# Query and key weights in four pieces instead of two, and four early banks emptied before the first of them is split

## The chip, the cores and the metric

The kernel runs on all 8 cores of one Trainium2 chip. Each core computes one of the 8 sequences of the batch and needs nothing from the others. The metric is the time of the slowest core in microseconds (us).

## The reference

One decoder layer with three sublayers, each followed by a layer norm, on `x` of 8 x 512 tokens x 256 channels:

```
# 1: causal linear attention, 16 heads of 64, gated
qkv = (x @ w_qkv).reshape(b, t, 3, H, D); gate = sigmoid(x @ w_gate)
q = elu(q) + 1; k = elu(k) + 1
kv = cumsum(k[..., None, :] * v[..., :, None]); k_cum = cumsum(k)
out = einsum(q, kv) / (einsum(q, k_cum) + 1e-6) * gate
x = layernorm(x + out @ w_out)
# 2: cross-attention to ctx, 16 heads of 16, softmax
x = layernorm(x + softmax(qh @ kh.T / 4) @ vh @ W_o + b_o)
# 3: spectral layer: fft, complex matrix, ifft
x = layernorm(x + real(ifft(fft(x) @ w)) + bias)
```

## The kernel before

Each core has five engines with a program of their own, tied together by semaphores: TensorE (PE) multiplies, ScalarE (ACT) and VectorE (DVE) empty PSUM banks and prepare operands, GpSimd (POOL) does some side work, SyncE (SP) issues most of the DMAs in a fixed written order.

A product in full precision is made from three matmuls: each operand is split into a high part (`_hi`) and the rest (`_lo`). For a weight, `load` (SP) brings the raw values of a "piece" into a landing area; ACT's `split` (L841 in the trace) copies them rounded into `_hi`; DVE's `split` (L1026) writes raw minus `_hi` into `_lo`. The counters `w_hi_done` and `w_lo_done` count finished pieces, so all pieces are split in the order of their numbers: CTX0, KEY, CTX1, VALUE, XT, VG0, QK0, VG1, VG2, VG3, OUT0, QK1, OUT1, QO. VG is values and gates of four heads (512 KB), QK is queries and keys of eight heads (1 MB), XT is `x` transposed.

The front of the program, in PE's order: keys of the context into the banks S0 and S1; values of the context into OA and OB; `values_gate` for four token tiles of head group 0, in turn into T0, T1, T0, T1; `project_qk(0, side)` of head pair 0 into PJ0 and PJ1; `values_gate` for two tiles of group 1; then the loop over eight head pairs, which starts with `pair_scores(0)` (L506). PE's `claim(bank)` waits until the bank's last content was taken. The six early tiles are the list `EARLY`; `FIRST_PAIR_AT` is 4, the place of the first pair between them.

ACT's part in the front: after the splits it empties S0 (`first_of_keys(0)`, L869 and L870), then in the loop over `EARLY` T0 (`values_gate`, L853 and L854), S1, T1, splits VG1, empties T0 and T1 again, and at the fifth tile does `elu(0)` and `elu(1)` (L846, L847) from PJ0 and PJ1. DVE splits, adds the value bias to OA and OB (L1131), then finishes the elu (L1032), which frees PJ0 and PJ1. `pair_scores(p)` waits for that.

In the pair loop, `SPLIT_IN` says at the end of which pair ACT splits further pieces; DVE does the same pieces one pair later. In the loop SP also moves the split context keys into a stack of rows (12 DMAs, L293) once the last query/key piece is split, since the stack takes the place where that piece landed.

Of the kernel before, what the change touches and what calls it, by code (L numbers as in the profile page):

```python
# [1 line left out]

# [2 lines left out]

# [7 lines left out]

# [4 lines left out]


# [3 lines left out]


def decoder_kernel(nc, x, x_turned, ctx_turned, w_kv, w_vg, w_qk, w_out, w_qo, qk_bias, b_v, b_o, w_spec_in, f_bias,
                   consts, dft, out):

# [13 lines left out]

    with ExitStack() as stack:
        def sb(name, shape, dt=F32):  # L50
            return stack.enter_context(nc.sbuf_tensor(name, shape, dt))

        def sem(name):
            return stack.enter_context(nc.semaphore(name))


# [3 lines left out]

        WK, WV, WQ, WO = range(4)
        wx_hi, wx_lo = (sb(n, [P, 4, NC, C], F32R) for n in ("wx_hi", "wx_lo"))

        mix_hi, mix_lo = (sb(n, [P, NC, C], F32R) for n in ("mix_hi", "mix_lo"))

# [5 lines left out]

        qk_col, bqs_col = sb("qk_col", [P, 2, NC]), sb("bqs_col", [P, NC])
        bk_col, bq_col = qk_col[:, 0], qk_col[:, 1]


        land = sb("land", [P, NT, C])

        xw = sb("xw", [P, NT, C])

# [5 lines left out]

# [11 lines left out]


# [3 lines left out]

# [5 lines left out]

        def three_parts():
            return take(3 * T // 2, BF16).rearrange("p (k t) -> p k t", k=3)  # L110


# [4 lines left out]


        raw_late = arena[:, at[0] - 2 * T:at[0]]
        raw_ctx = xw[:].rearrange("p t c -> p (t c)")  # L120
        at[0] = at_tail
# [3 lines left out]

# [9 lines left out]

# [4 lines left out]

# [7 lines left out]

# [3 lines left out]

# [40 lines left out]

        CTX0, KEY, CTX1, VALUE, XT, VG0, QK0, VG1, VG2, VG3, OUT0, QK1, OUT1, QO = range(14)  # L200

        def k_tiles(r, k=NC):
            return r.rearrange("p (k c) -> p k c", k=k)

        def pair_of(r):
            return r.rearrange("p (w k c) -> p w k c", w=2, k=NC)

        def eight_heads(a, n):
            return a.rearrange("p k (s c) -> p k s c", s=2)[:, :, :, n * 512:(n + 1) * 512]

        def queries_keys(r):
            return r.rearrange("p (k s c) -> p k s c", k=NC, s=2)

# [7 lines left out]
            QK0: (eight_heads(wqk_hi[:], 0), eight_heads(wqk_lo[:], 0), queries_keys(raw[:, 2048:4096]), w_qk[0]),  # L221
# [4 lines left out]
            QK1: (eight_heads(wqk_hi[:], 1), eight_heads(wqk_lo[:], 1), queries_keys(keys_area[:, 2048:4096]), w_qk[1]),  # L226
# [4 lines left out]

        SPLIT_IN = {0: (VG2, VG3), 1: (OUT0, QK1), 3: (OUT1,), 4: (QO,)}
        raw_landed = [sem(f"raw_landed_{n}") for n in pieces]

        EARLY = [(0, t) for t in range(NT)] + [(1, t) for t in range(2)]
        FIRST_PAIR_AT = 4

        def values_in(p):  # L240
            return [(p // 2 + 1, 2 * (p % 2) + i) for i in range(2)] if 1 <= p < 6 else []

# [7 lines left out]

        TURN_ATT, PROJECT_ATT, NORM_ATT, TURN_X2, TURN_FIRST = 22, 23, 24, 28, 30
        TURN_BANKS = [S1, PJ1]

# [3 lines left out]

        X1_BANKS = [[T0, T1], [OB, T0]]

        def unit(i):

            u, rest = divmod(i, 2 * H)
            return u, rest // 2, 2 * u + rest % 2

        block = stack.enter_context(nc.Block())  # L270

        @block.sync
        def _(sp):
            def load(n):
                sp.dma_start(pieces[n][2], pieces[n][3]).then_inc(raw_landed[n], 16)

# [3 lines left out]

            for n in (CTX0, KEY, CTX1, VALUE, XT, VG0, QK0, VG1):
                load(n)
            sp.dma_start(ident_mask[:], consts).then_inc(ident_landed, 16)
            load(VG2)

            wait_split(CTX1)
            load(VG3)
            load(QK1)
            sp.dma_start(land[:], x).then_inc(x_landed, 16)

            def stack_term(n, parts, part, dst, landed):

                sp.dma_start(dst[n * HD:(n + 1) * HD], parts[:, part]  # L293
                             ).then_inc(landed, 16)


# [4 lines left out]

            wait_split(QK1)
# [10 lines left out]

            def stack_queries(u, m):
                ts = slice(u * HALF, (u + 1) * HALF)

                sp.wait_ge(q_first_ready, 2 * u + m + 1)
                for n, (_key_part, part) in enumerate(TERMS):
                    if n == FIRST_TERMS:
                        sp.wait_ge(q_part_ready[u], m + 1)  # L320
                    stack_term(n, parts_q[m][:, :, ts], part, qs[:, 8 * m:8 * m + 8, ts], queries_stacked[u][m])

# [7 lines left out]

# [7 lines left out]
            for u in range(2):  # L338

                sp.wait_ge(normed_by_act, 3 + u)  # L340
                if u == 1:

                    sp.wait_ge(out_ready, 1)
                sp.dma_start(out[:, 2 * u:2 * u + 2, :], xw[:, 2 * u:2 * u + 2, :]
                             ).then_inc(stored, 16)
            sp.wait_ge(stored, 32)

        @block.gpsimd
        def _(pool):
            own = [0]  # L350

            def after(ins):

                own[0] += 1
                ins.then_inc(pool_done, 1)
                pool.wait_ge(pool_done, own[0])

# [4 lines left out]

# [3 lines left out]

# [7 lines left out]

            pool.wait_ge(w_lo_done, QK1 + 1)
            pool.memset(ks[STACK:STACK + 2], 1.0).then_inc(filled, 1)  # L378
            pool.wait_ge(filled, 7)

# [7 lines left out]

# [4 lines left out]

# [4 lines left out]

        @block.tensor
        def _(pe):  # L400
            uses = dict.fromkeys(BANKS, 0)

            def claim(bank):

                if uses[bank]:
                    pe.wait_ge(evacuated[bank], uses[bank])
                uses[bank] += 1

            def evacuated_last(*banks):

                for bank in banks:
                    pe.wait_ge(evacuated[bank], uses[bank])

# [5 lines left out]

            def turn(src, bank, u, c):  # L420

# [4 lines left out]

# [6 lines left out]

            def project_half(banks, w, u):

# [12 lines left out]

            def add_bias(sums, bias):

# [3 lines left out]

# [4 lines left out]

# [3 lines left out]

            def add_tile(bank, a, w, u, c, start):

# [5 lines left out]

# [6 lines left out]

# [3 lines left out]

            def weight(n):
                return wx_hi[:, n], wx_lo[:, n]

# [4 lines left out]

# [7 lines left out]

# [11 lines left out]

# [4 lines left out]

            def contributions(p):

# [8 lines left out]

# [6 lines left out]

# [4 lines left out]

# [11 lines left out]


# [13 lines left out]

# [10 lines left out]

            COS, SIN, NCOS = range(3)

            def spectrum(s, f):

# [9 lines left out]


            for p in range(PAIRS):
# [4 lines left out]

                if not last_pair:
                    pe.wait_ge(w_lo_done, (QK0, QK1)[(p + 1) // 4] + 1)
# [17 lines left out]

# [16 lines left out]

            def mix_matrix(s, tab):

# [9 lines left out]


            spectrum(1, 1)
            mix_matrix(0, COS)


            for u in range(2):

# [7 lines left out]

            pe.sem_inc(residual_free, 1)

            mix_matrix(1, SIN).then_inc(mix_full, 1)

            last_units = {}

# [3 lines left out]

# [9 lines left out]

            def max_rows(grp):

# [7 lines left out]

# [5 lines left out]

            probs_use, sums_use = {}, {}

# [12 lines left out]

            def weigh(n):
                grp, kt = STEPS[n]

# [9 lines left out]

            def turn_back(grp):

# [5 lines left out]


            turned = {}

# [4 lines left out]

            def add_turned(sums, i, w, u, c):

# [6 lines left out]

                    last.then_inc(full_dve[bank], 1)

# [3 lines left out]

            def begin_attention(u):

# [3 lines left out]

# [4 lines left out]

# [6 lines left out]

# [9 lines left out]

# [17 lines left out]

# [9 lines left out]

            pe.wait_ge(mix_lo_done, 1)
            mix(0)

# [6 lines left out]

        @block.scalar
        def _(act):
            seen = dict.fromkeys([*full_act, "variance", "scale"], 0)

# [3 lines left out]

# [3 lines left out]

# [3 lines left out]

# [3 lines left out]

            def elu(side):

# [3 lines left out]

            def values_gate(g, t, banks):

# [5 lines left out]

# [4 lines left out]

            act.dma_start(qk_col[:], qk_bias).then_inc(cols_landed, 16)
            for n in range(CTX0, BELOW_PAIRS):
                split(n)

# [6 lines left out]

# [3 lines left out]

            act.wait_ge(filled, 6)
            for n, (g, t) in enumerate(EARLY):
                if n == 1:
                    first_of_keys(1)  # L880
                if n == 2:
                    split(VG1)
                if n == FIRST_PAIR_AT:

                    act.wait_ge(w_lo_done, BELOW_PAIRS)
                    for side in range(2):
                        elu(side)
# [12 lines left out]

            def root(halves):

# [4 lines left out]

            def norm(tiles, sums):

# [7 lines left out]

            def spectrum_part(s):

# [3 lines left out]

# [5 lines left out]

# [10 lines left out]

# [10 lines left out]

            act.activation(rs_e[:], eps_col[:], ACT.Exp)

            def max_rows(i):

# [4 lines left out]

# [3 lines left out]

# [3 lines left out]

# [18 lines left out]

# [8 lines left out]

# [4 lines left out]

            def after(ins):

# [3 lines left out]

# [3 lines left out]

# [4 lines left out]

# [6 lines left out]

# [4 lines left out]

# [5 lines left out]

            def sum_states():

# [12 lines left out]

# [7 lines left out]

            def gated(half, p, bank, at0):

# [10 lines left out]

# [4 lines left out]

            def norm_statistics(halves, sums, rooted):

# [16 lines left out]

            def scales(halves, rooted):

# [24 lines left out]

# [3 lines left out]

# [9 lines left out]

# [40 lines left out]

# [8 lines left out]

# [7 lines left out]

# [8 lines left out]

# [18 lines left out]

# [60 lines left out]
```

## Time and profile before

| what | value |
|---|---|
| median of 3 runs | 229.72 us (229.05 to 230.07) |
| span of the profiled execution, slowest core (core 6) | 228.7 us |
| spans of the eight cores | 223.2 to 228.7 us |
| PE busy | 199.8 us (87%) |
| DVE, ACT, POOL busy | 146.2, 110.6, 28.3 us |

The span runs from a core's first instruction to its last. No other time of the profiled execution itself is listed; the 1.0 us between its longest span and the median of the runs is what lies around the span together with the scatter of the runs. PE is the busiest engine by far. A row of a timeline gives start, duration, engine, line, operation and, in square brackets, idle time before it and what ended it.

### The profile page before, as it was taken

The numbers are of one execution on the slowest core, as the hardware profiler recorded it, in microseconds if no ns is written. First come the engines' busy times: TensorE is split into PE (matmuls) and PEld (weight loads), VectorE is DVE, ScalarE is ACT, GpSimd is POOL, SyncE is SP. The second block draws the span as 40 slices with busy tenths as digits, with TensorE's granted clock in tenths as the row PEclk, the third lists the DMA queues.
The fourth block names the chain that finished last, engine by engine and source line by source line (L and its number), as shares of the span: only waits on it lengthen the run. The fifth ranks groups of instructions, "written<-read, shape, count | busy, mean of one in ns | idle before, by whom it ended". The sixth has DMA issues, their size and how long they took to land.

```text
span 228.7 us, 3757 instructions; the slowest of 8 cores (223.2 to 228.7 us)
## 1 busy us (share of the span) xinstructions
PE 199.8 (87%) x1436; PEld 142.5 (62%) x1436; DVE 146.2 (64%) x347; ACT 110.6 (48%) x218; POOL 28.3 (12%) x28
## 2 busy tenths in 40 slices
PE   0790699999999999999999988589999999999960
PEld 0580577978797878878989967114444444746750
DVE  1520544889797476676766365699898988362284
ACT  3513944656513544252401347303767677597333
POOL 8300750000047000000000002800000000000000
PEclk9997589999999999999999999855999999999999
DMA  4999921000059902005000002302200000000002
GB/s 148 289 111 269 346 57 44 1 3 1 0 142 127 101 3 73 19 3 229 0 4 0 0 0 58 83 1 70 72 0 1 4 4 5 1 0 3 0 0 92
DMA packets 8481, 13.51 MB, mean 59 GB/s; under 512 B 1168, under 2 KB 5968, under 8 KB 8208
## 3 DMA queue, kind: packets, MB, share of 16 engines
q1 hardware_dynamic: 8192, 13.01, 21.5%
q0 software_dynamic: 128, 0.26, 2.0%
q8 instruction: 11, 0.18, 0.3%
q14 instruction: 6, 0.05, 0.1%
q10 hardware_dynamic: 144, 0.00, 0.0%
HBM read 9.57 MB, written 0.52 MB: 44 GB/s over the span
## 4 chain that ended last, share of the span: by engine, by line
PE 70%; DVE 12%; DMA 9%; SPq 2%; ACT 2%; issue 2%; ACTq 1%; DVEq 0%
PE ps_PJ L416 18%; PE ps_OA L721 8%; DMA arena<-in_w_qk 8%; PE ps_T L708 5%; PE ps_S L679 4%; PE ps_T L416 4%; PE ps_S L506 4%; DVE rowmax L1183 3%; PE ps_OB L546 3%; PE ps_OA L546 3%; PE ps_PJ L585 2%; PE ps_PJ L708 2%; PE ps_S L416 2%; DVE state L1045 2%; PE ps_PJ L679 2%
## 5 line engine op out<-in xcount | busy, mean ns | idle before, releaser
L1183 DVE TENSOR_REDUCE rowmax<-ps_S 128x1 f32<-128x512 f32 x43 | 28.3, 685 | 5.8 <-PE ps_S L679 5.2
L975 ACT ACTIVATE arena<-ps_T 128x512 f32<-128x512 f32 x43 | 24.8, 595 | 9.4 <-PE ps_T L708 9.3
L679 PE MATMUL ps_S<-keys_area,arena 96*128 96x512 bf16 x43 | 19.1, 451 | 3.8 <-DMA arena<-arena 2.6
L721 PE MATMUL ps_OA<-arena,v 128*32 128x256 f32 x256 | 20.4, 391 | 0.2 <-ACT arena L967 0.2
L708 PE MATMUL ps_T<-arena,keys_area 98*128 98x256 bf16 x86 | 16.8, 284 | 0.0
L846 ACT ACTIVATE arena<-ps_PJ 128x512 f32<-128x512 f32 x16 | 9.6, 598 | 14.0 <-PE ps_PJ L416 14.0
L1032 DVE SCALAR_TENSOR_TENSOR arena<-arena 128x512 f32<-128x512 f32 x16 | 11.1, 692 | 7.1 <-ACT arena L847 6.9
L1183 DVE TENSOR_REDUCE rowmax<-ps_PJ 128x1 f32<-128x512 f32 x21 | 14.4, 686 | 1.3 <-PE ps_PJ L679 0.8
L975 ACT ACTIVATE arena<-ps_PJ 128x512 f32<-128x512 f32 x21 | 12.5, 596 | 3.5 <-PE ps_PJ L708 3.5
L416 PE MATMUL ps_PJ<-ta_hi,wqk_hi 128*128 128x512 f32 x32 | 14.1, 442 | 0.0
L859 ACT ACTIVATE arena<-ps_T 128x384 f32<-128x384 f32 x8 | 3.9, 493 | 18.6 <-PE ps_T L513 18.6
L416 PE MATMUL ps_T<-wvg_hi,ta_hi 128*128 128x512 f32 x12 | 5.8, 486 | 7.7 <-ACT gates L854 7.7
L416 PE MATMUL ps_PJ<-ta_hi,wqk_lo 128*128 128x512 f32 x32 | 12.6, 394 | 0.0
L416 PE MATMUL ps_PJ<-ta_lo,wqk_hi 128*128 128x512 f32 x32 | 12.6, 393 | 0.0
L708 PEld LDWEIGHTS ps_T<-arena,keys_area 98*128 98x128 bf16 x86 | 7.7, 101 | 7.6 <-issue 5.8
L1053 DVE TENSOR_TENSOR arena<-ps_S,ident_mask 128x512 f32<-128x512 f32 x16 | 10.3, 684 | 3.2 <-PE ps_S L506 3.2
L378 POOL MEMSET keys_area<- 2x8192 bf16 x1 | 6.9, 6919 | 33.8 <-DVE wqk_lo L1026 33.8
L721 PEld LDWEIGHTS ps_OA<-arena,v 128*32 128x32 f32 x256 | 5.1, 107 | 9.5 <-issue 8.2
L679 PEld LDWEIGHTS ps_S<-keys_area,arena 96*128 96x128 bf16 x43 | 4.3, 102 | 9.9 <-DVE rowmax L1183 5.9
L853 ACT ACTIVATE v<-ps_PJ 128x256 f32<-128x256 f32 x10 | 3.8, 385 | 13.5 <-PE ps_PJ L416 13.5
L416 PE MATMUL ps_PJ<-wvg_hi,ta_hi 128*128 128x512 f32 x20 | 8.7, 435 | 1.7 <-DVE arena L1032 1.7
L384 POOL TENSOR_TENSOR gates<-gates,arena 128x256 f32<-128x256 f32 x2 | 1.3, 668 | 68.7 <-ACT gates L937 68.5
(228 smaller groups left out, 510.3 us busy)
## 6 DMA issues: line engine op xcount, KB each, us to landing
keys_area<-arena SPq DMA_DIRECT2D x12, 128.0 KB, 5.5
arena<-arena SPq DMA_DIRECT2D x24, 64.0 KB, 2.5
arena<-in_w_qk SPq DMA_DIRECT2D x1, 1024.0 KB, 17.3
keys_area<-in_w_vg SPq DMA_DIRECT2D x2, 512.0 KB, 18.5
keys_area<-in_w_qk SPq DMA_DIRECT2D x1, 1024.0 KB, 19.7
arena<-in_w_out SPq DMA_DIRECT2D x2, 512.0 KB, 3.8
arena<-in_dft SPq DMA_DIRECT2D x1, 768.0 KB, 4.9
xw<-in_ctx_turned SPq DMA_DIRECT2D x2, 256.0 KB, 4.2
```

What stands on the lines that cost most here:

```text
L378: pool.memset(ks[STACK:STACK + 2], 1.0).then_inc(filled, 1)
L416: last = pe.matmul(out, lhs[i], rhs[j], start=start and n == 0, stop=stop and n == 2, skip_group_check=True)
L506: last = pe.matmul(ps[SB[h]][:, ch], k1[hd, p % 2, ch], q1[hd, p % 2, ch], start=True, stop=True)
L546: last = pe.matmul(o[:, h * V1:(h + 1) * V1], sT[:, h, ch], v1[:, (p // 2) % 2, c, 2 * (p % 2) + h, :], start=(c == 0 and h == 0), stop=Tr ...
L679: pe.matmul(ps[bank][:], qs[0:STACK, h, t * P:(t + 1) * P], ks[0:STACK, h, :], start=True, stop=True).then_inc(full_dve[bank], 1)
L708: last = pe.matmul(ps[bank][:, e * HALF:(e + 1) * HALF], ks[0:STACK + 2, h, kt * P:(kt + 1) * P], qs[0:STACK + 2, h, u * HALF:(u + 1) * HA ...
L721: last = pe.matmul(ps[OA][32 * j:32 * j + 32, 0:HALF], v2[:, kt, 4 * (grp % 4) + j, :], probs[:, n % 2, j, :], start=(kt == 0), stop=(kt = ...
L846: act.activation(e_part[:, side, :], ps[PJ[side]][:], ACT.Exp)
L975: act.activation(probs[:, n % 2, 2 * jj:2 * jj + 2, :], ps[bank][:].rearrange("p (h t) -> p h t", h=2), ACT.Exp).then_inc(evacuated[bank], 1)
L1032: dve.scalar_tensor_tensor(dst, e_part[:, side, :], 1.0, r_part[:, side, :], ALU.min, ALU.add).then_inc(evacuated[PJ[side]], 1)
L1053: dve.tensor_tensor(sT[:, h, :].rearrange("p (c t) -> p c t", c=NT), ps[SB[h]][:].rearrange("p (c t) -> p c t", c=NT), causal.unsqueeze(1) ...
L1183: dve.tensor_reduce(dst, ps[bank][:], X, ALU.max).then_inc(evacuated[bank], 1)
```

## The change

The query/key weights come in four pieces of four heads each (512 KB): QK0 and QK1 are loaded in the front, QK2 and QK3 later. The order of the pieces is now CTX0, KEY, CTX1, VALUE, XT, VG0, QK0, VG1, QK1, VG2, VG3, OUT0, QK2, QK3, OUT1, QO. QK1 lands in `land`, so the load of `x` into `land` waits for QK1's split. QK3 is split a pair later than QK2. ACT splits QK0 inside the loop over the early tiles, at the third of them, and QK1 at the fifth, ahead of the elu.

```diff
-CTX0, KEY, CTX1, VALUE, XT, VG0, QK0, VG1, VG2, VG3, OUT0, QK1, OUT1, QO = range(14)
+CTX0, KEY, CTX1, VALUE, XT, VG0, QK0, VG1, QK1, VG2, VG3, OUT0, QK2, QK3, OUT1, QO = range(16)
-    QK0: (eight_heads(wqk_hi[:], 0), eight_heads(wqk_lo[:], 0), queries_keys(raw[:, 2048:4096]), w_qk[0]),
+    QK0: (four_heads(wqk_hi[:], 0), four_heads(wqk_lo[:], 0), queries_keys(raw[:, 2048:3072]), w_qk[0]),
+    QK1: (four_heads(wqk_hi[:], 1), four_heads(wqk_lo[:], 1), queries_keys(raw_land), w_qk[1]),
-SPLIT_IN = {0: (VG2, VG3), 1: (OUT0, QK1), 3: (OUT1,), 4: (QO,)}
+SPLIT_IN = {0: (VG2, VG3), 1: (OUT0, QK2), 2: (QK3,), 3: (OUT1,), 4: (QO,)}
 # SP
-for n in (CTX0, KEY, CTX1, VALUE, XT, VG0, QK0, VG1):
+for n in (CTX0, KEY, CTX1, VALUE, XT, VG0, QK0, VG1, QK1):
     load(n)
...
 load(VG3)
-load(QK1)
+load(QK2)
+load(QK3)
+wait_split(QK1)
 sp.dma_start(land[:], x).then_inc(x_landed, 16)
...
-wait_split(QK1)
+wait_split(QK3)
 # PE
-pe.wait_ge(w_lo_done, (QK0, QK1)[(p + 1) // 4] + 1)
+pe.wait_ge(w_lo_done, QK[(p + 1) // 2] + 1)
 # ACT
-for n in range(CTX0, BELOW_PAIRS):
+for n in range(CTX0, QK0):
     split(n)
...
     if n == 2:
+        split(QK0)
+    if n == 3:
         split(VG1)
     if n == FIRST_PAIR_AT:
         act.wait_ge(w_lo_done, BELOW_PAIRS)
+        split(QK1)
         for side in range(2):
             elu(side)
     values_gate(g, t, TB)
 # DVE
 split(VG1)
+split(QK1)
```

ACT's order in the front, from the split of VG0 to the emptying of PJ0 and PJ1, before the change (a row is line, operation, what it writes and reads, and its shape; `arena<-ps_S` empties S0 or S1, `v<-ps_T` and `gates<-ps_T` empty T0 or T1):

```order
L841 ACTIVATE wvg_hi<-arena 128x2x512
L841 ACTIVATE wqk_hi<-arena 128x4x512
L869 ACTIVATE arena<-ps_S,qk_col 128x512
L870 ACTIVATE arena<-ps_S,qk_col 128x512
L875 ACTIVATE bqs_col<-qk_col 128x2
L853 ACTIVATE v<-ps_T 128x4x64
L854 ACTIVATE gates<-ps_T 128x256
L869 ACTIVATE arena<-ps_S,qk_col 128x512
L870 ACTIVATE arena<-ps_S,qk_col 128x512
L853 ACTIVATE v<-ps_T 128x4x64
L854 ACTIVATE gates<-ps_T 128x256
L841 ACTIVATE wvg_hi<-keys_area 128x2x512
```

The same place after the change, from the emptying of S1 on (the rows for S0 and T0 stand directly behind the split of VG0; the line numbers are those of the changed file, where L669 is ACT's split, L690 and L691 empty S1, L677 and L678 empty T0 or T1, L672 and L673 are the elu):

```order
L690 ACTIVATE arena<-ps_S,qk_col 128x512
L691 ACTIVATE arena<-ps_S,qk_col 128x512
L677 ACTIVATE v<-ps_T 128x4x64
L678 ACTIVATE gates<-ps_T 128x256
L669 ACTIVATE wqk_hi<-arena 128x4x256
L677 ACTIVATE v<-ps_T 128x4x64
L678 ACTIVATE gates<-ps_T 128x256
L669 ACTIVATE wvg_hi<-keys_area 128x2x512
L677 ACTIVATE v<-ps_T 128x4x64
L678 ACTIVATE gates<-ps_T 128x256
L669 ACTIVATE wqk_hi<-land 128x4x256
L672 ACTIVATE arena<-ps_PJ 128x512
```

The split of the first query/key piece moved behind the first emptying of S0, T0, S1 and T1, and a second query/key split stands directly ahead of the elu.

DVE's order from the split of XT to the first elu, after the change (L824 is DVE's split, L914 the value bias, L829 the elu):

```order
L824 TENSOR_TENSOR ta_lo<-arena,ta_hi 128x1024
L824 TENSOR_TENSOR wvg_lo<-arena,wvg_hi 128x2x512
L824 TENSOR_TENSOR wqk_lo<-arena,wqk_hi 128x4x256
L824 TENSOR_TENSOR wvg_lo<-keys_area,wvg_hi 128x2x512
L824 TENSOR_TENSOR wqk_lo<-land,wqk_hi 128x4x256
L914 TENSOR_TENSOR v<-ps_OA,bv_rows 128x16x16 x2
L914 TENSOR_TENSOR v<-ps_OB,bv_rows 128x16x16 x2
L829 SCALAR_TENSOR_TENSOR arena<-arena 128x512 x2
```

Before, the row that reads `land` was not there, and the first `wqk_lo` row was twice as long; now the second half of it stands between the split of VG1 and the value bias.

## Rows read from the trace of the kernel before

**Rows 1.** The page: granted TensorE clock in 40 equal slices, tenths of full speed.
```profile
PEclk9997589999999999999999999855999999999999
```

**Rows 2.** Spans and mean granted clock of two of the cores.
```profile
core 4: 227.4 us, clock 0.955
...
core 6: 228.7 us, clock 0.947
```

**Rows 3.** Core 6, chain that ended last: start us, us, what.
```profile
3.56 17.29 DMA arena<-in_w_qk
...
24.86 5.49 PE ps_T L416 x12
30.35 2.92 PE ps_PJ L416 x12
33.27 2.80 PE ps_T L416 x12
36.08 1.09 PE ps_S L506 x16
```

**Rows 4.** Core 6, PE in order of time.
```profile
24.86 0.80 PE L416 MATMUL ps_T<-wvg_hi,ta_hi 128*128 128x512 f32 x1 [7.75 <-ACT gates L854]
```

**Rows 5.** Core 6, ACT in order of time.
```profile
11.25 1.06 ACT L841 ACTIVATE wvg_hi<-arena 128x1024 fp32r<-128x1024 f32 x1 [0.74 <-DMA arena<-in_w_vg]
20.87 1.91 ACT L841 ACTIVATE wqk_hi<-arena 128x2048 fp32r<-128x2048 f32 x1 [8.56 <-DMA arena<-in_w_qk]
22.69 0.67 ACT L869 ACTIVATE arena<-ps_S,qk_col 128x512 bf16<-128x512 f32 x1
...
26.63 1.06 ACT L841 ACTIVATE wvg_hi<-keys_area 128x1024 fp32r<-128x1024 f32 x1
```

**Rows 6.** Core 6, DVE in order of time.
```profile
27.72 1.41 DVE L1026 TENSOR_TENSOR wvg_lo<-keys_area,wvg_hi 128x1024 fp32r<-128x1024 f32 x1 [2.62 <-ACT wvg_hi L841]
29.05 0.74 DVE L1131 TENSOR_TENSOR v<-ps_OA,bv_rows 128x256 f32<-128x256 f32 x2
...
33.19 0.69 DVE L1032 SCALAR_TENSOR_TENSOR arena<-arena 128x512 f32<-128x512 f32 x1 [2.73 <-ACT arena L847]
```

**Rows 7.** Core 6, busy time by stretch; last: PEclk, DMA share, GB/s.
```profile
14.00:18.00 4.00, 3.11 (x15) 2.23 (x14) 0.00 (x0) 0.00 (x0) 0.00 (x0) 1.00 1.01 122
```

**Rows 8.** Core 6, DMA of 0 to 40 us: packets, MB, share; issues.
```profile
q0 software_dynamic: 128, 0.26, 11.6%
...
keys_area<-in_w_vg SPq DMA_DIRECT2D x2, 512.0 KB, 18.5
...
fb_row<-in_f_bias POOLq DMA_DIRECT2D x1, 1.0 KB, 13.9
```

**Rows 9.** Core 1, the same view of the same stretch.
```profile
q0 software_dynamic: 128, 0.26, 1.7%
```

**Rows 10.** Core 4, PE in order of time.
```profile
17.06 0.50 PE L416 MATMUL ps_T<-wvg_hi,ta_hi 128*128 128x512 f32 x1 [2.05 <-DVE wvg_lo L1026]
...
23.41 0.79 PE L416 MATMUL ps_T<-wvg_hi,ta_hi 128*128 128x512 f32 x1 [3.29 <-ACT gates L854]
...
34.60 1.16 PE L506 MATMUL ps_S<-arena 64*128 64x128 f32 x16
```

**Rows 11.** Core 3, PE in order of time.
```profile
16.97 0.50 PE L416 MATMUL ps_T<-wvg_hi,ta_hi 128*128 128x512 f32 x1 [2.14 <-DVE wvg_lo L1026]
```

**Rows 12.** Core 3, busy time by stretch, columns as for core 6.
```profile
18.00:22.00 4.00, 3.58 (x9) 2.39 (x8) 0.24 (x1) 2.19 (x2) 0.00 (x0) 0.60 1.04 357
```

**Rows 13.** Core 6, DVE in pair 3 of the loop.
```profile
77.49 0.16 DVE L1062 TENSOR_SCALAR den<-ps_OA 128x4 f32<-128x4 f32 x1 [0.94 <-PE ps_OA L546]
...
80.23 0.16 DVE L1062 TENSOR_SCALAR den<-ps_OB 128x4 f32<-128x4 f32 x1 [1.33 <-PE ps_OB L546]
```

**Rows 14.** Core 6, DMA issues of SP in the pair loop.
```profile
65.81 8.68 SPq L293 DMA_DIRECT2D keys_area<-arena  x12
89.03 0.34 SPq L275 DMA_DIRECT2D arena<-in_w_qo  x1
```

More of the change, by code:

```diff
@@ L120, in decoder_kernel @@
         raw_ctx = xw[:].rearrange("p t c -> p (t c)")
+        raw_land = land[:].rearrange("p t c -> p (t c)")
         at[0] = at_tail
@@ L194, in decoder_kernel @@
         filled = sem("filled")
-        CTX0, KEY, CTX1, VALUE, XT, VG0, QK0, VG1, VG2, VG3, OUT0, QK1, OUT1, QO = range(14)
+        CTX0, KEY, CTX1, VALUE, XT, VG0, QK0, VG1, QK1, VG2, VG3, OUT0, QK2, QK3, OUT1, QO = range(16)
+        QK = (QK0, QK1, QK2, QK3)
         def k_tiles(r, k=NC):
@@ L206, in pair_of, with four_heads @@
             return r.rearrange("p (w k c) -> p w k c", w=2, k=NC)
-        def eight_heads(a, n):
-            return a.rearrange("p k (s c) -> p k s c", s=2)[:, :, :, n * 512:(n + 1) * 512]
+        def four_heads(a, n):
+            return a.rearrange("p k (s c) -> p k s c", s=2)[:, :, :, n * 256:(n + 1) * 256]
         def queries_keys(r):
@@ L225, in decoder_kernel @@
             OUT0: (wout_hi[:, 0:4], wout_lo[:, 0:4], k_tiles(raw_late, 4), w_out[:, 0:4]),
-            QK1: (eight_heads(wqk_hi[:], 1), eight_heads(wqk_lo[:], 1), queries_keys(keys_area[:, 2048:4096]), w_qk[1]),
+            QK2: (four_heads(wqk_hi[:], 2), four_heads(wqk_lo[:], 2), queries_keys(keys_area[:, 2048:3072]), w_qk[2]),
+            QK3: (four_heads(wqk_hi[:], 3), four_heads(wqk_lo[:], 3), queries_keys(keys_area[:, 3072:4096]), w_qk[3]),
             OUT1: (wout_hi[:, 4:8], wout_lo[:, 4:8], k_tiles(raw_late, 4), w_out[:, 4:8]),
@@ L375, in _ @@
                 pool.wait_ge(k_part_ready, m + 1)
-            pool.wait_ge(w_lo_done, QK1 + 1)
+            pool.wait_ge(w_lo_done, QK3 + 1)
             pool.memset(ks[STACK:STACK + 2], 1.0).then_inc(filled, 1)
@@ L1252 @@
     w_gate = by_partition(L0_attn_w_gate)
-    four, eight = 256, 512
+    four = 256
     angle = 2 * np.pi * (np.outer(np.arange(n), np.arange(n)) % n) / n
@@ L1257 @@
         "w_vg": np.stack([np.concatenate([w[:, :, g * four:(g + 1) * four] for w in (w_v, w_gate)], 2) for g in range(4)]),
-        "w_qk": np.stack([np.stack([w[:, :, e * eight:(e + 1) * eight] for w in (w_q, w_k)], 2) for e in range(2)]),
+        "w_qk": np.stack([np.stack([w[:, :, e * four:(e + 1) * four] for w in (w_q, w_k)], 2) for e in range(4)]),
         "w_out": by_partition(L0_attn_w_out),
```

## The prediction

> **What bounds the kernel now.** I read the clock line of the page and the spans of the cores first, since the slowest core is the metric. The granted TensorE clock falls twice in the first three quarters of the span: in slices 4 to 6 (17 to 34 us) and again at slice 26 [rows 1]. The slowest core is core 6 with 228.7 us; core 4 is close behind with 227.4 [rows 2].
>
> The chain that ended last says what sets the front on core 6: the DMA of the first query/key piece, issued at 3.56, lands 17.29 later at 20.85, and only then do TensorE's early tiles start, at 24.86 [rows 3]. From there to the end the chain is nearly all PE, so each microsecond by which the pair loop starts earlier is one off the end. That start is the row at 36.08; what follows takes 228.7 - 36.1 = 192.6 us [rows 2, 3].
>
> PE's own timeline shows that it does not wait for those weights. It stood 7.75 us, from 17.11 to 24.86, for ACT's `gates` row, that is for T0 to be emptied [rows 4]. The bank held an early tile that was finished long before. ACT was to blame: after the split of VG0 at 11.25 it stood 8.56 us for the QK0 landing, split it for 1.91, and only then emptied S0 [rows 5]. The order, not the data, holds PE. In the same stretch the clock fell: 12 matmuls took 5.49 us, and the same 12 took 2.80 three microseconds after [rows 3].
>
> **The change, part by part, on core 6.**
>
> *The four emptyings.* From the row at 22.69 to the one at 26.63 ACT empties S0, T0, S1 and T1, 3.94 us [rows 5]. Moved behind the VG0 split, which ends at 12.31, they end at 16.3 or when T1 is full: PE's second tile ended at 17.11 [rows 4], and with 0.55 for one emptying (the 3.94 less about 1.4 for each of S0 and S1, halved) that is 17.7. So PE goes straight on with tiles three and four, 2.80 at full clock [rows 3], and is done at 19.9. The wait of 7.75 goes.
>
> *When QK0 lands.* VG0 had landed at 11.2 [rows 5], QK0 9.6 us after it. In that time all 16 DMA engines were busy and yet moved 122 GB/s [rows 7]: the broadcasts that POOL issued (queue q0) took 11.6% of 40 us, 4.64 us of every engine, for 0.26 MB [rows 8]; on core 1 the same bytes took 1.7%, 0.68 us [rows 9]. I leave the 4.64 whole and halve the rest, 5.0 us for 1 MB to 2.5: QK0 lands at 18.3. Bounds: 13.7, if the broadcasts fell behind it, and 20.85, if the smaller piece gained nothing.
>
> The Trainium skill speaks against the cut here: "DMA: Bandwidth & Descriptors", section "Bandwidth", advises batches of at least 1 MiB, and section "Anatomy of one DMA" fits about 2.0 us per DMA apart from its bytes. As an estimate by that page the two halves would take 2.0 us more than the whole, and QK0 would land near 20.3.
>
> *QK0 to the first pair's projection.* ACT splits half a piece in 1.06 (the VG0 and VG1 splits have the same 1024 columns) [rows 5]. DVE needs 1.41 beside POOL's work [rows 6], half of the old QK0 split being the lower bound, near 1.15. 18.3 + 1.06 + 1.41 = 20.8. PE waits there from 19.9, 0.9 us, then does the projection in 2.92 and two tiles of group 1 in 2.80 [rows 3]: 26.5. VG1 is not late for them; its split follows QK0's on ACT.
>
> *The new row ahead of the elu.* QK1 has as many bytes ahead of it as VG1 had before, and VG1 and VG2 landed 18.5 after issue, from an issue at 4.04: at most 22.5 [rows 8]. ACT stands at that split with `elu(0)`, `elu(1)` and the emptying of the group 1 tiles queued behind it; DVE's `wqk_lo`, the value bias and the elu wait for it, and PE's `pair_scores(0)` for them. 22.5 + 1.06 + 1.41 + 1.48 (four bias rows, two of 0.74 each for OA and OB) + 1.38 (two elu of 0.69) [rows 6] = 27.9. That is later than PE's 26.5, so DVE's chain sets the pair loop's start and PE waits 1.4 us. The broadcasts, which the value bias also needs, are there by about 21.0 [rows 8]. Bounds: never under PE's 26.5; a QK1 landing as fast as VG1 behind QK0's new time would give that.
>
> So core 6 starts its pairs at 27.9 instead of 36.1: 8.2 off, span 220.5. The account by waits agrees: 7.75 and 2.69 of half clock go, 0.9 and 1.4 come.
>
> *The pair loop.* QK2 in pair 1 is half of what stood there. QK3's split is new in pair 2 on ACT and in pair 3 on DVE, 1.2 to 1.4. DVE has 0.94 and 1.33 of idle there behind it [rows 13], so it is hidden; without that cover it would cost 1.2. SP's 12 stacking DMAs, 8.68 us of issue from 65.81, start one pair later, about 12 us on in the program, and still end before the next load in the queue at 89.03 [rows 14]. The load of `x` now waits for QK1's split near 25 and is used in pair 2, over 20 us later. POOL's memset of two stack rows moves with QK3 and is needed only after the loop. All at nothing.
>
> **The slowest core is then another.** Core 6 had the latest QK0, but cores 3 and 4 had a late VG0: PE stood 2.14 and 2.05 us for `wvg_lo` and began its early tiles at 16.97 and 17.06 [rows 10, 11], which the change does not touch. On core 4: tiles to 19.9; ACT empties T0 at 19.0, S1 at 20.4, T1 at 21.0. QK0 is no matter: PE restarted at 23.41 [rows 10], and on core 6 the landing lay 4.0 ahead of the restart, so here the whole 1 MB was in at 19.4. Split 1.06 and 1.41: 23.4; PE, done with its tiles at 22.7, goes on, 5.72: 29.1. ACT meanwhile: T0, VG1, T1, QK1 = 0.55 + 1.06 + 0.55 + 1.06 from 22.0: 25.2. DVE 1.41 + 1.48 + 1.38: 29.5. Against 34.60 [rows 10] that is 5.1 off, span 222.3. Core 3 comes to the same 0.1 earlier, but its clock was at 0.60 over 18 to 22 us right after its wait [rows 12]: 3.2 us at half clock, up to 1.6 lost, part of it in waits that are there anyway. I take the slowest core at 222.4, between the 222.2 without that loss and the 223.8 with all of it, nearer the lower since core 4 had the same wait and kept its clock until its longer one. Sum against the profile's own span: 228.7 - 6.3 = 222.4. The median of the runs lies 1.0 above the span: 229.7 - 6.3 = 223.4.
>
> **Rivals.**
>
> *No late VG0 in most runs.* Then core 6's sum holds for the slowest: 220.5 to 221.3 in the span, 221.5 to 222.2 in time. Against it: two or three of eight cores were late in the one execution that I see. 0.14.
>
> *The clock falls in the front after all.* PE has several short waits now instead of one long. Core 3 shows half clock after 2.14 us of idle [rows 11, 12]. A fall that reaches into the projections, or a second one, costs 1.6 to 3.2: 225.0 to 226.6. 0.15.
>
> *Splitting the piece does nothing.* If QK0 lands at 20.85 as before, core 6 has 23.3 for its `wqk_lo`, 29.0 after 5.72 of PE, and 29.4 by the longer chain of ACT and DVE (QK0, T0, VG1, T1, QK1): span 222.0. The time stays at 223.4, since the reordering alone carries it. This also covers the page's estimate above, so no chance of its own hangs on that rule.
>
> *The first pair is not what counts* (a later wait takes it back: the stacking, the `x` load, QK3 on DVE). PE is busy throughout the loop on its own work, so only a wait over 8 us would eat all; gain 0, time 229 to 230. 0.03.
>
> *Slower.* ACT now stands at QK1 ahead of the elu. It decides from the point at which QK1 lands later than 36.1 - 5.3 = 30.8 on the slowest core (5.3 is the chain from landing to pair 0). 1.5 MB of QK0, VG1 and QK1 from 11.2 on would need an average under 80 GB/s; the slow stretch had 122 [rows 7], at which QK1 lands near 24 and costs 1.5. At 70 GB/s it lands at 33.7 and the kernel takes 232.6. 0.02.
>
> **The numbers.** The likeliest case, 223.4, has 0.66, with a range of its own of 222.2 to 225.0. The range over all cases reaches down into the first rival and up through the second: 220.9 to 226.6. A measurement of this kernel tells about 0.5% (1.1 us) from no change. Faster by more than that takes all but the last two rivals, 0.95; within it 0.03; slower 0.02.
>
> **What the profile after would show.** PE's idle of 7.75 for `gates` gone on every core; QK0's split on ACT behind four emptyings; QK0 landing near 18.3 where the broadcasts are slow; pair 0 between 27 and 30 us on all cores, with PE waiting at most 1.5 for the elu; ACT waiting for the landing of QK1 into `land` on a core with slow broadcasts, none on a core with a late VG0; the cores closer together than before, and the slowest one of those with a late VG0; 192.6 us from pair 0 to the end, unchanged. The prediction is wrong if pair 0 starts after 31, if the time from there to the end grows, or if the clock line still shows a long half-clock stretch ahead of the pairs.

## The result and the profile after

| | kernel before | changed kernel |
|---|---|---|
| median of 15 runs | 229.72 us (229.05 to 231.84) | 227.54 us (225.4 to 244.45) |
| ratio, with 95% interval | | 0.988 (0.985 to 0.991) |
| slowest core of the profiled execution | core 6, 228.7 us | core 2, 226.9 us |
| fastest core of the profiled execution | 223.2 us | 219.6 us |

The kernel is 1.2% faster (0.9% by the medians) where 2.7% was forecast; 227.54 lies above the range. The ratios here leave out the slow runs, those over 1.5% above the fastest of their kernel, which in this kernel trims its tail too, so the medians over all runs are given beside them.

The spans of the changed kernel's cores and their mean granted clock:

```profile
core 2: 226.9 us, clock 0.949
...
core 4: 223.8 us, clock 0.948
...
core 6: 219.6 us, clock 0.968
core 7: 224.5 us, clock 0.956
```

This is the whole story in short. Core 6, the one that set the time before [rows 2], is now the fastest of all with 219.6, 0.9 better than forecast. Over the 11 executions that the ratio counts, the median of all core spans is 222.1 us; over 22 of the kernel before, run beside the first experiments, it is 226.1: 4.0 off. But the mean of the slowest of eight went from 228.05 only to 225.45: 2.6 off.

On core 6 of the changed kernel PE's waits in the front (start, duration, operation, idle time and its releaser) are small:

```profile
21.11 0.51 PE L319 MATMUL ps_PJ<-ta_hi,wqk_hi 128*128 128x512 f32 x1 [0.63 <-DVE wqk_lo L824]
27.20 1.16 PE L392 MATMUL ps_S<-arena 64*128 64x128 f32 x16 [0.24 <-issue]
```

The wait of 7.75 us for T0 [rows 4] is gone, 0.63 stands in its place, and pair 0 starts at 27.20, not at 36.08 [rows 3]. In the row of pair 0 PE waits for nothing: the elu is ready.

Core 2 is where the time is. Its chain (start, us, what):

```profile
3.07 14.06 DMA arena<-in_w_vg
...
17.15 1.06 ACT wvg_hi L669
...
18.24 1.24 DVE wvg_lo L824
...
19.52 2.94 PE ps_T L319 x6
...
27.48 3.04 PE ps_PJ L319 x12
30.52 2.79 PE ps_T L319 x12
33.31 0.25 issue
33.56 1.16 PE ps_S L392 x16
```

The DMA at its head is no longer the query/key piece but the piece ahead of it, VG0, landed at 17.13. Three rows further, the first six matmuls took 2.94 us, twice the 1.40 that six of the 2.79 further down come to. The reader sees why in the stretch from 18 to 22 us on this core (busy time of PE, PEld, DVE, ACT, POOL; clock, DMA share, GB/s): clock 0.66.

```profile
18.00:22.00 4.00, 2.48 (x6) 2.00 (x7) 1.22 (x1) 1.56 (x4) 2.41 (x3) 0.66 1.01 323
```

PE had stood 4.22 us for `wvg_lo` ahead of it:

```profile
19.52 0.79 PE L319 MATMUL ps_T<-wvg_hi,ta_hi 128*128 128x512 f32 x1 [4.22 <-DVE wvg_lo L824]
```

ACT, meanwhile, did not stand for QK0. Its rows on core 2:

```profile
17.15 1.06 ACT L669 ACTIVATE wvg_hi<-arena 128x1024 fp32r<-128x1024 f32 x1 [3.47 <-DMA arena<-in_w_vg]
...
25.01 1.06 ACT L669 ACTIVATE wqk_hi<-arena 128x1024 fp32r<-128x1024 f32 x1
```

The second row has no idle time, where the one of before had 8.56 [rows 5]; so it is on all eight cores. Ahead of their pairs six of the eight cores now keep the full clock; in the kernel before one did. The DMA rows of core 2, 0 to 40 us (for the last: KB, us from issue to landing):

```profile
q0 software_dynamic: 128, 0.26, 7.2%
...
arena<-in_w_vg SPq DMA_DIRECT2D x1, 512.0 KB, 14.1
```

### The profile page after: what moved, and what is told of

It reads as the page before. It is cut to its first block, busy times and chain, and to the rows that moved or that the text cites. A ratio compares the mean times of both kernels' runs of the same rounds, so it can differ in the third digit from the quotient of the medians.

```text
span 226.9 us, 3764 instructions; the slowest of 8 cores (219.6 to 226.9 us)
## 1 busy us (share of the span) xinstructions
PE 201.2 (89%) x1436; PEld 142.2 (63%) x1436; DVE 146.8 (65%) x349; ACT 110.6 (49%) x220; POOL 27.3 (12%) x28
## 4 chain that ended last, share of the span: by engine, by line
PE 70%; DVE 13%; DMA 7%; ACT 4%; SPq 2%; issue 2%; ACTq 0%; DVEq 0%
PE ps_PJ L319 18%; PE ps_OA L572 8%; DMA arena<-in_w_vg 6%; PE ps_T L561 5%; PE ps_S L537 4%; PE ps_S L392 4%; DVE rowmax L960 4%; PE ps_T L319 3%; PE ps_OB L426 3%; PE ps_OA L426 3%; PE ps_PJ L459 2%; PE ps_PJ L561 2%; PE ps_S L319 2%; DVE state L840 2%; PE ps_PJ L537 2%
## 5 line engine op out<-in xcount | busy, mean ns | idle before, releaser
L537 PE MATMUL ps_S<-keys_area,arena 96*128 96x512 bf16 x43 | 19.7, 467 | 3.4 <-DMA arena<-arena 2.6
L572 PE MATMUL ps_OA<-arena,v 128*32 128x256 f32 x256 | 20.9, 398 | 0.2 <-ACT arena L774 0.2
L672 ACT ACTIVATE arena<-ps_PJ 128x512 f32<-128x512 f32 x16 | 9.6, 597 | 13.3 <-PE ps_PJ L319 13.1
L829 DVE SCALAR_TENSOR_TENSOR arena<-arena 128x512 f32<-128x512 f32 x16 | 11.0, 690 | 3.8 <-ACT arena L673 3.6
L319 PE MATMUL ps_PJ<-ta_hi,wqk_lo 128*128 128x512 f32 x32 | 12.6, 394 | 0.0
L319 PE MATMUL ps_PJ<-ta_lo,wqk_hi 128*128 128x512 f32 x32 | 12.6, 392 | 0.0
L677 ACT ACTIVATE v<-ps_PJ 128x256 f32<-128x256 f32 x10 | 3.8, 384 | 13.5 <-PE ps_PJ L319 13.5
L319 PE MATMUL ps_S<-tb_hi,wx_hi 128*128 128x512 f32 (+1 forms) x8 | 3.8, 475 | 7.1 <-DVE wx_lo L824 7.1
L537 PE MATMUL ps_PJ<-keys_area,arena 96*128 96x512 bf16 x21 | 9.9, 472 | 0.0
```

The lines of the kernel that those rows point to most:

```text
L319: last = pe.matmul(out, lhs[i], rhs[j], start=start and n == 0, stop=stop and n == 2, skip_group_check=True)
L537: pe.matmul(ps[bank][:], qs[0:STACK, h, t * P:(t + 1) * P], ks[0:STACK, h, :], start=True, stop=True).then_inc(full_dve[bank], 1)
L572: last = pe.matmul(ps[OA][32 * j:32 * j + 32, 0:HALF], v2[:, kt, 4 * (grp % 4) + j, :], probs[:, n % 2, j, :], start=(kt == 0), stop=(kt = ...
L672: act.activation(e_part[:, side, :], ps[PJ[side]][:], ACT.Exp)
L829: dve.scalar_tensor_tensor(dst, e_part[:, side, :], 1.0, r_part[:, side, :], ALU.min, ALU.add).then_inc(evacuated[PJ[side]], 1)
```

## The experiments

Five rounds each, beside the kernel before on the same chip. "VG0" is the start of ACT's split of VG0 on the latest of the eight cores of the profile. The ratio is to the kernel before.

| kernel | median us | ratio (95%) | VG0, latest |
|---|---|---|---|
| changed, second look | 228.49 | 0.981 (0.974 to 0.988) | 15.36 |
| order only | 229.98 | 1.000 (0.997 to 1.003) | 15.71 |
| pieces only | 228.44 | 0.992 (0.989 to 0.995) | 16.14 |
| broadcasts later | 224.14 | 0.973 (0.969 to 0.977) | 13.27 |
| broadcasts doubled | 229.35 | 0.984 (0.977 to 0.991) | 16.55 |
| before, broadcasts later | 225.54 | 0.981 (0.976 to 0.987) | 12.77 |
| one load, two splits | 226.43 | 0.984 (0.979 to 0.989) | 15.41 |
| bias row on SyncE | 224.55 | 0.976 (0.970 to 0.982) | 14.07 |
| S1 later, broadcasts later | 226.45 | 0.986 (0.982 to 0.990) | 14.60 |
| broadcasts later, again | 224.34 | 0.977 (0.974 to 0.981) | 13.37 |
| filler matmuls | 226.52 | 0.987 (0.983 to 0.991) | 17.05 |
| changed, third look | 226.26 | 0.985 (0.981 to 0.989) | 13.84 |

### The changed kernel, a second and a third time

No edit.

> The changed kernel once more, for a second look at all eight cores. Theory A: how late VG0 lands on the worst core is drawn anew in every execution, and with it the slowest core; the change didn't move it. Then the ratio is again 0.985 to 0.991, another core than core 2 is the slowest, and VG0 lands between 11 and 17 us. Theory B: the change itself makes VG0 land late, since the queue behind it is filled with more and smaller pieces; then VG0 lands at 15 us or later on two or more cores here too.

Core 7 was the slowest this time, 225.3 us, with VG0 at 15.36; the seven others had it by 13.43 and took 219.5 to 221.5. The kernel before had 14.69 at the latest, and the next run, whose queue in the front is that of the kernel before, 15.71. So the two or more late cores of theory B did not come, and a late VG0 does not need the small pieces: it was split at 15 us or later on 6 of 40 cores with small pieces (five profiles) and on 3 of 24 with the 1 MB piece (three profiles). A small effect of the pieces is not excluded by that. The ratio, 0.981, lies below the range that I gave; the six times reach from 224.53 to 229.96, and by the medians, 228.49 against 229.77, it is 0.994.

> The changed kernel a third time, beside the three others. Theory A: ratio 0.985 to 0.992, one or two cores with VG0 at 15 us or later, and these are the slowest.

The ratio is 0.985, as expected. VG0 came by 13.84 on all cores here, so "15 us or later" did not; the core with 13.84, core 5, was still the slowest by 1.9 us. Between the three looks the median wanders from 226.26 to 228.49: that is this kernel's scatter, and theory A.

### Each half of the change alone

Order only: the kernel before with

```diff
-            for n in range(CTX0, BELOW_PAIRS):
+            for n in range(CTX0, QK0):
                 split(n)
...
                 if n == 2:
+                    split(QK0)
+                if n == 3:
                     split(VG1)
```

> The kernel before with the reordering of ScalarE alone: the whole 1 MB piece QK0 is split at the third early tile. What was forecast: the reordering carries the gain; the longer split (1.91 and 2.3 instead of 1.06 and 1.3 us) costs PE up to 1.9 us ahead of the first projection, but the second query/key split is not ahead of the elu. Theory A (the pieces don't touch VG0's landing): pair 0 starts 0 to 1.5 us later after VG0's arrival than with the change, ratio 0.985 to 0.998. Theory B (small pieces make VG0 late): VG0 lands by 14.7 us at the latest as in the kernel before, and the ratio is at or under the changed kernel's, 0.975 to 0.987.

Pieces only: the changed kernel with these lines turned back.

> The changed kernel with QK0 split by ScalarE ahead of the four early emptyings again, as before: the four pieces without the reordering. If the four pieces alone are worth something: QK0 is half as large and lands up to 2.5 us earlier, so ratio 0.985 to 0.993. If the reordering carries it: 0.993 to 1.003. Theory B adds that VG0 lands later than in the kernel before on the worst core (15 us or more).

The reordering alone is worth nothing in the time, against what I had forecast of it: the mean of the slowest of eight is 228.1 with it and without, though the median of all core spans fell from 226.1 to 224.7. On core 2 of that kernel, PE:

```profile
24.82 0.50 PE L416 MATMUL ps_PJ<-ta_hi,wqk_hi 128*128 128x512 f32 x1 [2.93 <-DVE wqk_lo L1028]
```

All eight cores have this row with 2.93 or 2.94: PE is through its four tiles and stands for the long split, 1.91 on ACT and then DVE's. The wait for T0 is gone, and this one stands in its place. On seven of the eight the clock was at half for a stretch in the front, as on seven of eight in the kernel before. The pieces alone give 0.8%, as expected if they are worth something; there PE still stands for T0, for example on core 1:

```profile
21.09 0.50 PE L319 MATMUL ps_T<-wvg_hi,ta_hi 128*128 128x512 f32 x1 [3.34 <-ACT gates L678]
```

Together they leave 0.63. Neither half does it, since each leaves PE a wait: 2.9 us on all eight cores with the order alone, 1.9 to 5.6 us on six of eight with the pieces alone.

### One load, two splits

QK0 and QK1 come in one 1 MB load and are split in two halves (likewise QK2 and QK3); VG1 lands in `land`, VG2 in the third quarter of `keys_area`, and the load of QK2 and QK3 waits for QK1's split.

```diff
+raw_landed[QK1], raw_landed[QK3] = raw_landed[QK0], raw_landed[QK2]
+wide = {QK0: (keys_area[:, 0:2048], 0), QK2: (keys_area[:, 0:2048], 1)}
...
+if n in (QK1, QK3):
+    return
+dst, src = (queries_keys(wide[n][0]), w_qk[wide[n][1]]) if n in wide else (pieces[n][2], pieces[n][3])
```

> The changed kernel with QK0 and QK1 brought by one 1 MB load as before (and QK2 and QK3 by another), but split in two halves as after. Theory D (the length of the split ahead of the first projection is what counts, not the size of the load; ScalarE reaches QK0 after it has landed either way): PE waits 0.6 us for the first query/key split as in the changed kernel, ratio 0.984 to 0.993. Rival (the smaller load counts): ScalarE stands for the landing of QK0, PE waits 1.5 to 3 us there, ratio 0.994 to 1.003.

The ratio is 0.984, as good as the change. PE on core 3:

```profile
22.90 0.50 PE L325 MATMUL ps_PJ<-ta_hi,wqk_hi 128*128 128x512 f32 x1 [0.63 <-DVE wqk_lo L830]
```

0.63 again, though ACT did stand for the landing on core 0, where PE waited 1.87. So it is the length of the first split that the four pieces are good for, and the size of the load matters on one core of eight at most. The Trainium skill's "DMA: Bandwidth & Descriptors", section "Bandwidth", asks for batches of at least 1 MiB; here neither size shows an advantage beyond the half per cent that these runs can tell.

### The broadcasts later, twice over, and in the kernel before

```diff
+            pool.wait_ge(raw_landed[VG0], 16)
-            pool.dma_start(bv_rows[:], b_v.partition_broadcast(P)).then_inc(rows_landed, 16)
+            pool.dma_start(bv_rows[:], b_v.partition_broadcast(P)).then_inc(values_bias_landed, 16)
-            pool.dma_start(bo_rows[:], b_o.partition_broadcast(P)).then_inc(rows_landed, 16)
-            pool.dma_start(fb_row[:], f_bias.unsqueeze(0)).then_inc(rows_landed, 16)
...
             # behind the work on the keys
+            pool.dma_start(bo_rows[:], b_o.partition_broadcast(P)).then_inc(rows_landed, 16)
+            pool.dma_start(fb_row[:], f_bias.unsqueeze(0)).then_inc(rows_landed, 16)
```

> The changed kernel, but GpSimd issues the broadcast of b_v only once VG0 has landed, and those of b_o and the last bias after its work on the keys. Theory C (the slow broadcasts share the 16 DMA engines with XT, VG0 and QK0 and make VG0 late by up to their 4.6 us): VG0 lands at 11 to 13 us on every core, PE's early tiles start at 14 to 15.5, pair 0 at 26.5 to 28.5, ratio to the kernel before 0.965 to 0.978. Rival: the eight cores' own loads contend and the broadcasts don't matter: VG0 still lands at 15 us or later on some core, ratio 0.984 to 0.992. If b_v lands too late for VectorE's value bias, DVE waits there and the gain is smaller.

> The later broadcasts once more, on the same chip as the next two, to set them against each other. Theory C: ratio 0.969 to 0.979 as in the first run; VG0 landed by 13.5 us on all eight cores.

The ratios are 0.973 and 0.977, the medians 224.14 and 224.34: the fastest kernel of the study. That is 0.8% beyond the changed kernel run beside it, both times by the ratios, and 1.9 and 0.8% by the medians. VG0 was there by 13.4 on all sixteen cores. The slowest two cores of the second profile:

```profile
core 5: 222.1 us, clock 0.955
core 6: 221.4 us, clock 0.954
```

The slowest is cut and the rest hardly moved: against the third look at the changed kernel, run beside the second of these, the mean of the slowest of eight fell from 224.4 to 222.6 and the median of all core spans from 221.4 to 220.8. The same edit on the kernel before:

> The kernel before, with the broadcast of b_v issued only once VG0 has landed and the others after GpSimd's work on the keys. ScalarE stands at QK0's landing here, so the broadcasts that come after VG0 still share the engines with QK0. Theory C: VG0's late landings go, but half of the broadcast (b_v alone, up to 2.3 us) still delays QK0: QK0 lands 1 to 3 us earlier on the worst core, ratio 0.985 to 0.997. If the slowest core were drawn by VG0 in the kernel before as well, as much would be gained as in the changed kernel: 0.975 to 0.984.

The ratio is 0.981, more of a gain than I expected (0.985 to 0.997). It lies in the range for a slowest core set by VG0, but the trace shows another cause, QK0. ACT on core 7, where pair 0 starts last in that profile:

```profile
12.22 1.06 ACT L843 ACTIVATE wvg_hi<-arena 128x1024 fp32r<-128x1024 f32 x1 [0.56 <-DMA arena<-in_w_vg]
15.62 1.91 ACT L843 ACTIVATE wqk_hi<-arena 128x2048 fp32r<-128x2048 f32 x1 [2.33 <-DMA arena<-in_w_qk]
```

QK0, the full 1 MB, was there at 15.6, not at 20.9 [rows 5]; over the eight cores at 14.6 to 16.1 where the profile before had 16.4 to 20.9. At the worst that is 4.8 us earlier, not the 1 to 3 that I expected. With the broadcasts out of the way, the change is worth the step from 0.981 to 0.973 or 0.977, and these intervals overlap. Of the 2.3 to 2.7% between the kernel before and the fastest kernel, moving two broadcasts of 128 KB gives 1.9% by itself.

Broadcasts doubled: two more of the same size ahead, to places that nobody reads.

> The changed kernel with the two broadcasts issued twice: GpSimd first sends two more of the same size (128 KB each) to places that nobody reads. Theory C (broadcasts on the 16 DMA engines make VG0 and with it PE's early tiles late): queue q0's share doubles, VG0 or what follows lands up to 4 us later on the slow cores, ratio to the kernel before 0.995 to 1.015. Rival (loads of the eight cores contend by themselves): ratio as for the changed kernel, 0.985 to 0.991.

By the ratio, 0.984, the rival's number came out, but the six times reach from 225.85 to 249.8, and the median is 229.35 against 229.84 of the kernel before beside it, so nearly all of the change's gain was gone. As a time this is inconclusive. The rows of core 6, the slowest of that profile (PE, and DMA of 0 to 40 us), show how the broadcasts delay QK0:

```profile
26.48 0.79 PE L323 MATMUL ps_PJ<-ta_hi,wqk_hi 128*128 128x512 f32 x1 [4.99 <-DVE wqk_lo L829]
```

```profile
q0 software_dynamic: 224, 0.53, 26.0%
...
arena<-in_w_qk SPq DMA_DIRECT2D x1, 512.0 KB, 20.5
```

26.0% of 40 us is 10.4 us of every engine for half a megabyte, and QK0, half as large as before, landed 20.5 us after issue. VG0 came no later than in other profiles with early broadcasts: its split starts at 13.04 on this core and at 16.55 on the latest.

What the broadcasts do to VG0 is seen in the stretch of 12 to 14 us, while they run. Core 2 of the changed kernel, and core 1 of the first kernel with later broadcasts, DMA of that stretch (packets, MB, share; q1 is SyncE's queue):

```profile
q0 software_dynamic: 19, 0.08, 70.7%
q1 hardware_dynamic: 22, 0.09, 13.2%
```

```profile
q1 hardware_dynamic: 159, 0.58, 91.3%
```

Both cores were equally far at 8 us, before any broadcast: SyncE's queue had moved 1.20 and 1.18 MB. ACT then split VG0 at 17.15 on the one and at 13.27 on the other. Over all profiles it is the same. Of the 72 cores with early broadcasts, 21 had moved less than 1.3 MB by 8 us, and VG0's split starts at 14.6 on them in the mean; of the 40 with later ones, 22 were as far behind, and it starts at 12.6. On the cores that had moved more it is 12.3 and 11.8. The share of q0 over 40 us does not tell which core is late: it is 7.2% on core 2 of the changed kernel and 7.6% on its core 6, which had moved 1.43 MB by 8 us and had VG0 at 12.04, before the slow stretch. So the tail of VG0 is two things together, a queue that is behind at 8 us already, and the broadcasts that then meet it. The second was moved by these runs; the first is only read from the profiles, and its reason stays open.

### The bias row in SyncE's queue

`bv_rows` is loaded by `sp.dma_start` behind the identity; GpSimd issues the two others only after its work on the keys.

> The changed kernel with the broadcast of b_v issued by SyncE in its own queue behind QK1 and the identity, and none by GpSimd in the front. Theory C: nothing shares the engines with VG0 and QK0, VG0 lands by 13.5 us on every core, ratio 0.965 to 0.977, like the later broadcast of GpSimd or up to 0.5 percent under it. If a broadcast in SyncE's queue is as slow per byte as one of GpSimd, VG2 and VG3 behind it land later, which nothing waits for.

The ratio is 0.976, inside the range. VG0 came at 14.07 on one core (expected: by 13.5), so something else makes it late now and then, by less: SyncE's queue was behind there too, with 1.19 MB by 8 us. What holds it back stays open.

### S1 emptied behind QK0's split

On top of the later broadcasts:

```diff
-                if n == 1:
-                    first_of_keys(1)
                 if n == 2:
                     split(QK0)
+                    first_of_keys(1)
```

> The changed kernel with the later broadcasts (as in the run with rows later) and ScalarE splitting QK0 ahead of emptying S1, not behind it. On every core of the changed kernel PE waits 0.6 us for the first query/key low part although QK0 had long landed; ScalarE's 1.4 us for S1 stand ahead of it. If that wait is on the path: it falls to 0.1 us, ratio to the kernel before 0.1 to 0.4 percent under that of the later broadcasts, 0.966 to 0.976. Rival: VectorE's chain to the elu then sets pair 0 and nothing is gained.

The rival won, and more: 0.986, worse than the 0.977 beside it. PE on core 0:

```profile
19.96 0.50 PE L321 MATMUL ps_PJ<-ta_hi,wqk_hi 128*128 128x512 f32 x1 [0.16 <-DVE wqk_lo L825]
27.87 1.16 PE L394 MATMUL ps_S<-arena 64*128 64x128 f32 x16 [1.89 <-DVE arena L830]
```

The wait ahead of the projection fell to 0.16 as meant, and one of 1.88 or 1.89 for the elu came up on every core. VG1's split starts at 20.47 on ACT where it is 19.55 on the same core of the kernel beside it, and DVE is done with the elu at 27.51, not at 26.25; the first early tile starts only 0.1 later. In this chain also stands DVE's `wqk_lo` from `land`:

```profile
23.06 1.92 DVE L825 TENSOR_TENSOR wqk_lo<-land,wqk_hi 128x1024 fp32r<-128x1024 f32 x1 [0.19 <-ACT wqk_hi L671]
```

In the kernel beside it the same row takes 1.22, and it is `wvg_lo` ahead of it that takes 1.93. The one that runs beside POOL's last step on the keys is stretched, and POOL's step takes 2.03 where the same step for the first keys takes 1.17. The Trainium skill's "GPSIMD Engine Reference", section "Specifications", says that POOL shares its SBUF interfaces with VectorE and that the two contend when a DVE instruction has two SBUF inputs, as this one has; the trace agrees, with 0.7 us for DVE and 0.9 for POOL.

### Filler matmuls

```diff
+            for _n in range(10):
+                pe.matmul(ps[T0][:], wx_hi[:, WK, 0, 0:P], tb_hi[:, 0, :], start=True, stop=True)
             pe.wait_ge(w_lo_done, VG0 + 1)
```

> The changed kernel with ten more matmuls of 512 columns on PE (2.2 us at full clock, their result is overwritten) ahead of its wait for VG0. Question: is part of the late cores' loss the clock that falls after their wait? If so: a core whose VG0 lands late no longer shows half clock in the front, and takes 12.7 us from its first early tile to pair 0, not 14 to 15; cores with an early VG0 start up to 2 us later, so the slowest core gains at most 1 us and the median core loses about 1: ratio 0.983 to 0.993. If the fall is not tied to the wait: half clock in the front on one or two cores as before.

Core 3 of this profile had VG0 at 17.05, as late as core 2 of the changed kernel. PE, and the stretch of 18 to 22 us:

```profile
19.42 0.50 PE L319 MATMUL ps_T<-wvg_hi,ta_hi 128*128 128x512 f32 x1 [2.64 <-DVE wvg_lo L826]
...
32.20 1.16 PE L392 MATMUL ps_S<-arena 64*128 64x128 f32 x16 [0.24 <-issue]
```

```profile
18.00:22.00 4.00, 2.58 (x11) 2.13 (x12) 1.22 (x1) 2.29 (x7) 2.51 (x3) 1.00 1.04 370
```

The clock is 1.00 where it was 0.66, and pair 0 starts 12.78 after the first early tile, not 14.04. No core shows half clock ahead of its pairs, and all eight take 12.7 to 12.8. So a long wait for VG0 costs twice: the wait, and 1.3 us lost to the half clock behind it. Not every wait has that second cost: in the profile of the changed kernel the clock fell after waits of 4.22 and 2.68 us and not after the 2.18 of core 7. The cores with an early VG0 pay for the filler, so the time gains nothing: 0.987.

## Why the prediction was wrong

**The step that failed** is "The slowest core is then another", with its clause that PE "began its early tiles at 16.97 and 17.06 [rows 10, 11], which the change does not touch": it held the start of the latest core's early tiles fixed at 17.06. It is true that the change does not touch it, but 17.06 was the latest of eight draws in one execution. The next profiles drew 19.52, 17.73 and 16.21 for the changed kernel. In the kernel before, a late VG0 was hidden for the most part: every core stood for QK0 behind it anyway, until 20.9 at the worst. Once that wait was gone, VG0's tail set the slowest core, and the time is a maximum over eight. For the profiled execution, against my 222.3 for a late-VG0 core: first tile 19.52 and not 17.06, 2.5; from there to pair 0 14.0 and not 12.4, 1.6, of which 1.3 is the clock and 0.3 my sum; from pair 0 to the end 193.3 and not 192.8, 0.5. Together 4.6, and 226.9. The median run's longest span is 225.7, 3.3 above the 222.4 of the sum.

**What lies around the span** was mis-sized: 1.0 from a median and one span. In the runs listed the time is 1.7 to 1.9 above the longest span (228.72 for 226.9; 2.2 once). That is 0.8 of the 4.1 by which the median missed.

**The clock** was weighed and put at the low end: I took 222.4 "nearer the lower since core 4 had the same wait and kept its clock". The filler run shows that the fall does go with the long wait. My second rival, 225.0 to 226.6 with 0.15, comes nearer to 227.54, but by luck in the main: its clock fall, 1.6 to 3.2 us there, cost 1.3 on core 2, and the rest is the late VG0 and the time around the span, which it left alone.

**QK0's landing.** On core 6 it landed at 17.75 (14.2 us after an issue at 3.55), between the 18.3 of the sum and the lower bound and well ahead of the other estimate, 20.3; the broadcasts took 7.6% there and not the 11.6% reckoned with, so this does not weigh the estimate's 2.0 us. It did not matter, as ACT comes to QK0 at 18.65. But the reading of the broadcasts was right and stopped too soon: 4.64 us of every engine [rows 8] on a core whose VG0 was in at 11.2, ahead of them. I charged them to QK0 alone. Moving them shows that they delay VG0 too: it was split later than 14 us on 17 of 72 cores with early broadcasts (nine profiles, latest 13.84 to 17.15) and on 2 of 40 with later ones (five profiles, latest 12.77 to 14.60).

**"The reordering alone carries it"**, in the rival on splitting, was wrong: 1.000. In the changed kernel the landing is indeed no matter, but the split's own length is, 1.06 and 1.3 in place of 1.91 and 2.3 just where PE comes to stand.

**What held.** The 7.75 us wait for T0 was an order on ACT and went with it. PE's wait for the first low part, 0.9 forecast, is 0.63. Pair 0 on core 6 came at 27.20 against 27.9. The elu does not set it, though: the 1.4 us wait did not come, since QK1 had landed when ACT came to it; on core 2 DVE's elu ends at 33.2 and PE's tiles at 33.31, so there is no slack left there either, as the S1 run found. The pair loop and all behind it took 192.3 to 194.6, a mean of 193.3 over the eight cores, where the profile before had 192.9; with the order alone, whose loop is that of the kernel before, it is 193.3 too, so QK3's split, the stacking and the later load of `x` show no cost. The rise goes with the longer form of the second half-clock stretch, described below: five of eight cores have it in both of these profiles, one in the profile before.

**The signs.** Of those that the prediction named for being wrong, pair 0 after 31 came (33.56 on core 2), and a half-clock stretch ahead of the pairs on two cores (2 and 4), shorter than that of core 6 before. The cores were to be closer together and are further apart, 219.6 to 226.9 after 223.2 to 228.7. The slowest is one with a late VG0, as it said.

## What to carry to other kernels

When a wait that all cores share is removed, the next arrival down the line can set the time through its worst case over all cores, so read it on all of them and in more than one execution before putting a number to it. A wait of PE is often an order on the engine that empties its bank; but moving a step behind the emptying pays only if that step is then short enough for what stands behind it. Small broadcasts that nobody waits for early are worth issuing after the loads that somebody does: here 1.9% of the kernel before.

## What was not expected of the hardware

Two broadcasts of 128 KB each from GpSimd's queue took 1.7 to 2.5% of all 16 engines over 40 us on some cores and 4.6 to 13% on most, with the same bytes. What decides it stays open.

A second half-clock stretch, around 140 to 160 us, comes in two lengths. Two cores of the changed kernel over 150 to 160 us, the first of them core 6, the second core 5:

```profile
150.00:160.00 10.00, 10.00 (x88) 4.42 (x86) 8.93 (x17) 7.27 (x15) 0.00 (x0) 0.96 0.17 42
```

```profile
150.00:160.00 10.00, 10.00 (x65) 4.07 (x64) 7.26 (x13) 5.99 (x12) 0.00 (x0) 0.69 0.19 51
```

In the same 10 us one does 88 matmuls and the other 65. From pair 0 to the end core 6 needs 192.4 us and core 5 194.6. One core of eight had the long form in the profile before, five in that of the changed kernel, five with the order alone, one in the second look at the changed kernel; it comes with and without the change. In the changed kernel's profile the five cores with the long form take 193.3 to 194.6 us from pair 0 to the end, the three with the short one 192.3 to 192.7; core 2 has the long form.
